# One G matmul per tile as two of 64 tokens by 164 columns, with a diagonal operand of half the width

**Profile.** One profiled execution on the slowest core, in us unless ns is written; L12 is line 12 of the kernel. 1 busy time (PEld: TensorE's weight loads), 2 busy tenths in 40 slices (PEclk: granted clock), 3 DMA queues, 4 the chain that ended last, 5 costly groups with the idle time before them and its releaser, 6 DMA issues.

```text
span 758.6 us, 12855 instructions
## 1 busy us (share of the span) xinstructions
PE 678.7 (89%) x2558; PEld 471.8 (62%) x2558; DVE 674.9 (89%) x1542; ACT 523.9 (69%) x1753; POOL 517.8 (68%) x443
## 2 busy tenths in 40 slices
PE   0478999999979989899899899898989999998998
PEld 0256667676655757576667667575757676774483
DVE  2559999999979999999799999999999999989291
ACT  1257777777666868777767768686777777887293
POOL 6457796878758697978678787969687875572000
PEclk9999999999989999999989999999999999997699
DMA  6451212222120212121211203131212111100000
GB/s 199 129 196 40 75 42 65 53 51 65 14 77 29 82 33 73 43 73 43 62 42 23 93 18 86 28 85 30 74 42 75 43 47 66 46 1 29 0 1 1
DMA packets 56679, 43.08 MB, mean 57 GB/s; under 512 B 37007, under 2 KB 40335, under 8 KB 56352
## 3 DMA queue, kind: packets, MB, share of 16 engines
q1 hardware_dynamic: 51488, 41.08, 17.9%
q0 software_dynamic: 5120, 1.32, 1.8%
HBM read 40.41 MB, written 1.97 MB: 56 GB/s over the span
## 4 chain that ended last, share of the span: by engine, by line
PE 37%; DVE 27%; issue 17%; DMA 6%; POOL 6%; SPq 3%; ACT 2%; DVEq 2%; ACTq 0%; POOLq 0%
DVE chain L426 13%; PE Y L507 8%; DVE chain L391 8%; PE Y L509 7%; PE Y L508 7%; DVE pairs L358 3%; POOL x0g L219 3%; PE X L478 3%; DMA pairs<-scratch 3%; POOL fold L256 3%; DVE pairs_lo L365 2%; SPq L187 2%; ACT scaled L317 2%; DMA scratch<-x0g 2%; DMA x0g<-in_table,rows_now 1%
## 5 line engine op out<-in xcount | busy, mean ns | idle before, releaser
L317 ACT ACTIVATE scaled<-Y,xtok 128x128 f32<-128x128 f32 x1536 | 421.9, 380 | 128.1 <-PE Y L509 110.0
L507 PE MATMUL Y<-k1lo,x1hi 128*128 128x512 f32 x640 | 293.0, 458 | 22.8 <-DVE chain L426 21.2
L509 PE MATMUL Y<-k1hi,x1lo 128*128 128x512 f32 x640 | 254.6, 398 | 0.0
L508 PE MATMUL Y<-k1hi,x1hi 128*128 128x512 f32 x640 | 253.8, 397 | 0.0
L219 POOL DMA_INDIRECT x0g<-in_table,rows_now x160 | 197.7, 1236 | 42.1 <-issue 37.5
L426 DVE SCALAR_TENSOR_TENSOR chain<-Y,xtok,chain 128x128 f32<-128x128 f32 x768 | 211.4, 337 | 5.0 <-PE Y L509 4.8
L256 POOL TENSOR_TENSOR fold<-fold,scaled 128x512 f32<-128x512 f32 x128 | 173.8, 1358 | 28.3 <-ACT scaled L317 18.1
L507 PEld LDWEIGHTS Y<-k1lo,x1hi 128*128 128x128 f32 x640 | 121.1, 189 | 91.0 <-DVE chain L426 51.8
L256 POOL TENSOR_TENSOR fold<-scaled 128x512 f32<-128x512 f32 x64 | 90.7, 1417 | 87.3 <-ACT scaled L317 63.4
L508 PEld LDWEIGHTS Y<-k1hi,x1hi 128*128 128x128 f32 x640 | 121.5, 190 | 38.8 <-issue 14.6
L509 PEld LDWEIGHTS Y<-k1hi,x1lo 128*128 128x128 f32 x640 | 121.2, 189 | 29.7
(11 more groups left out here) (77 smaller groups left out, 468.2 us busy)
## 6 DMA issues: line engine op xcount, KB each, us to landing
pairs<-scratch SPq DMA_DIRECT2D x112, 240.0 KB
A<-scratch SPq DMA_DIRECT2D x16, 240.0 KB
k1raw<-in_k SPq DMA_DIRECT2D x1, 2560.0 KB, 10.3
x0g<-in_table,rows_now POOLq DMA_INDIRECT x160, 2.7
k2s<-in_k SPq DMA_DIRECT2D x1, 2560.0 KB, 9.2
scratch<-x0g SPq DMA_DIRECT2D x96, 20.0 KB, 1.7
pairs<-in_w SPq DMA_DIRECT2D x3, 256.0 KB, 2.8
w2s<-in_w SPq DMA_DIRECT2D x1, 512.0 KB, 3.9
```

Of the source, the lines that this page charges most:

```text
L317: ins = nc.scalar.activation(scaled[:, rank(c) - 1, i * O:(i + 1) * O], Y[(NCH * tile + c) % YB][:, i * O:(i + 1) * O], ACT.Copy, scale=xt ...
L507: nc.tensor.matmul(y, hi[:, tok], k1lo[:, cols], start=True, stop=False)
L508: nc.tensor.matmul(y, hi[:, tok], k1hi[:, cols], start=False, stop=False)
L509: nc.tensor.matmul(y, lo[:, tok], k1hi[:, cols], start=False, stop=True).then_inc(s_y, 1)
```

**Timings so far.**

| what | value |
|---|---|
| times, median and range | 758.27 us, 753.87 to 759.46 |
| profiled execution | 760.51 us, its span 758.6 us |
| TensorE matmuls busy | 678.7 us, 89% |
| VectorE busy | 674.9 us, 89% |
| ScalarE busy | 523.9 us, 69% |
| GpSimd busy | 517.8 us, 68% |
| chain that ended last | TensorE 37%, VectorE 27%, issue 17%, DMA 6%, GpSimd 6% |

**Computes.**

```python
e = stack([tbl_f[ids[:, f]] for f in range(40)], axis=1)   # 512 x 40 x 16
x = e
for k in (k0, k1, k2):                                     # 128 outputs each
    x = einsum('bhd,bmd,ohm->bod', x, e, k)
    outputs.append(sum(x, axis=-1))                        # over d
z = concatenate(outputs, axis=1)                           # 512 x 384
h = concatenate([z, dense_ctx], axis=1)
h = maximum(h @ W_top1 + b_top1, 0)
h = maximum(h @ W_top2 + b_top2, 0)
y = h @ W_top3
```

**Modification.** The operand keeps 4 columns per embedding instead of 8: tokens 0 to 63 belong to samples 0 to 3 and tokens 64 to 127 to samples 4 to 7, and both halves use the same columns. Two matmuls, each of 64 tokens (64 of TensorE's rows) by 164 columns, write to two neighbouring banks, and one copy takes both out. The second of these banks is that of the transposes, which move to its end, and become matmuls by every third column of the identity. Two waits order the two users of that bank.

```diff
+HB = SB // 2
-        diag = [sb(f"diag{i}", [P, MH, SB]) for i in range(2)]
+        diag = [sb(f"diag{i}", [P, MH, HB]) for i in range(2)]
-        mask = sb("mask", [P, SB])
+        mask = sb("mask", [P, HB])
-        TR = bank("TR")
-        GB = bank("GB")
+        GB2 = ctx.enter_context(nc.psum_tensor("GB2", [P, 2, BANK], f32))
+        GB, TR = GB2[:, 0, :], GB2[:, 1, :]
@@ GpSimd
-                        xtok[slot % 2][:, j, :].unsqueeze(2).to_broadcast([P, M, SB]),
-                        mask[:, :].unsqueeze(1).to_broadcast([P, M, SB]), ALU.mult).then_inc(s_diag, 1)
+                        xtok[slot % 2][:, j, :].unsqueeze(2).to_broadcast([P, M, HB]),
+                        mask[:, :].unsqueeze(1).to_broadcast([P, M, HB]), ALU.mult).then_inc(s_diag, 1)
@@ ScalarE
-                    nc.scalar.activation(xtok[par][:, :, :], TR[:, 0:TPG * PR].rearrange(
-                        "p (j m k) -> p j m k", j=TPG, k=KC)[:, :, :, 0], ACT.Copy).then_inc(s_xtok, 1)
+                    nc.scalar.activation(xtok[par][:, :, :], TR[:, BANK - TPG * M:].rearrange(
+                        "p (j m) -> p j m", j=TPG), ACT.Copy).then_inc(s_xtok, 1)
-                    G[:, :, bass.ds((T + 1) * SB, SB)],
-                    GB[:, 0:MH * SB].rearrange("p (m b) -> p m b", b=SB), ACT.Copy).then_inc(s_Gout, 1)
+                    G[:, :, bass.ds((T + 1) * SB, SB)].rearrange("p m (h b) -> p h m b", h=2),
+                    GB2[:, :, 0:MH * HB].rearrange("p h (m b) -> p h m b", b=HB), ACT.Copy).then_inc(s_Gout, 1)
@@ TensorE
                     if slot >= 0:
                         pe.wait_ge(s_xtok, g)
+                        pe.wait_ge(s_Gout, TPG * (g - 1) + XTOK_AT // NCH + 1)
                     for j in range(TPG):
-                        ins = nc.tensor.transpose(TR[:, j * PR:(j + 1) * PR],
-                                                  A3[(slot + 1) % 2][0:PR, j * P:(j + 1) * P], ident[0:PR, 0:PR])
+                        ins = nc.tensor.matmul(TR[:, BANK - (TPG - j) * M:BANK - (TPG - j - 1) * M],
+                                               A3[(slot + 1) % 2][0:PR, j * P:(j + 1) * P],
+                                               ident[0:PR, 0:PR:KC], start=True, stop=True)
-            def make_G(T, buf):
+            def make_G(T, buf, xtok=None):
                 pe.wait_ge(s_merge, MERGE * (T + 3))
                 pe.wait_ge(s_diag, T + 2)
                 pe.wait_ge(s_Gout, T + 2)
-                nc.tensor.matmul(GB[:, 0:MH * SB], x2[buf][:, :], diag[buf][:, :, :].rearrange(
-                    "p m b -> p (m b)"), start=True, stop=True).then_inc(s_G, 1)
+                if xtok is not None:
+                    pe.wait_ge(s_xtok, xtok)
+                for h in range(2):
+                    rows = slice(h * (P // 2), (h + 1) * (P // 2))
+                    ins = nc.tensor.matmul(GB2[:, h, 0:MH * HB], x2[buf][rows, :], diag[buf][rows, :, :].rearrange(
+                        "p m b -> p (m b)"), start=True, stop=True)
+                ins.then_inc(s_G, 1)
...
-                            make_G(T - 1, (tile - 1) % 2)
+                            after_transposes = j >= XTOK_AT // NCH and not (last and slot == GPB - 1)
+                            make_G(T - 1, (tile - 1) % 2, u * GPB + slot + 1 + after_transposes)
@@ constants
-    mask = (np.arange(P)[:, None] // D == np.arange(SB)[None, :]).astype(np.float32)
+    mask = (np.arange(P)[:, None] // D % HB == np.arange(HB)[None, :]).astype(np.float32)
```

**Predicted.** The prediction took VectorE as the tightest engine, busy 118.53 of 120 us in the steady stretch. From 758 us it took off 4 for TensorE and 10 for VectorE beside GpSimd's operand, giving 744 us, range 730 to 758.

**Effect.** Faster: a run takes 3.0% less time than it did.

The changed kernel takes 733.04 us (728.69 to 735.69), the kernel before in the same comparison 756.07 us: a ratio of 0.970, interval 0.966 to 0.975, or 23 us less. The profiled execution took 735.69 us with a span of 733.9 us.

A forecast was written before the change was run, and what follows sets the result against it.

The forecast's parts named there:

- The term for VectorE: VectorE's merges beside GpSimd's diagonal operand: half of 0.96 us comes back in one tile of three, 10 us.
- The term for TensorE: G's matmul as two side-by-side halves, 0.25 us per tile, and transposes of 40 columns: 4 us credited, mostly off the limit.
- The forecast's worse case: At G, halves don't run side by side: TensorE pays 0.3 us more per tile, 19 us; kernel about 758 or 768 us.
- The new waits: TensorE's half matmuls wait on the token copy, transposes on the copy of G; both priced near zero.

**Why the prediction was right, and where its terms were off.**

The forecast was 744 us from 758, by 10 us through GpSimd's shorter operation and 4 us through TensorE. The kernel took 733.04 us, inside the range of 730 to 758. The direction and the engine were right, and so was the mechanism (GpSimd's operation that builds the diagonal operand stretches VectorE's additions beside it); both terms were off, in opposite directions. By one profile each, until VectorE's last addition into x2 the shorter operation gave 30.2 us and the rest of the change took 5.9 back. That the sum still fell into the range is in part luck.

**Main cause.** GpSimd's operation on half as many columns stops holding up VectorE. With the operand put back at 320 columns and everything else of the change left in, the kernel took 758.01 us against 757.30 before it (ratio 1.004, interval 0.999 to 1.008). With half of the operand written in the old kernel, and its one G matmul kept, it took 722.40 us (ratio 0.958, interval 0.948 to 0.968).

**The term for VectorE was mis-sized, at 10 us.** It was worked out as half of the 0.96 us that two of the merges (the additions that bring a tile's chunks together) lose beside one operand, in one tile of three, with the operation halved to 0.4 us. The operation fell only from 0.80 to 0.56 us, and those two merges still gave 22.8 us of VectorE's time. Most of the loss sat elsewhere: in the third merge, the one that writes x2, which the forecast did not look at. It needs 0.29 us and took 1.36 us in the mean, in three tiles of four beside the fold (GpSimd's sum of ScalarE's chunks) and in the fourth 2.48 us, through operand and fold together. Its mean fell to 0.41 us, which is 58.9 us less of VectorE's time in the steady stretch. Until the last of these merges, the shorter operation alone saved 30.2 us. A mean of 1359 ns for an addition of 128 columns, beside 691 ns for one of 256, stood in the profile before and was the sign. Where it meets the fold decides: begun 0.06 us behind the fold's start it took 1.38 us, begun 0.16 us ahead of it 0.29.

**It is not in proportion.** With three quarters of the columns written 26.3 of those 30.2 us were there already, though GpSimd's operation was only 0.13 us shorter per tile, some 8 us over 64 tiles. Cutting the operand almost to nothing took another 7 us off the changed kernel (9.2 until the last merge), where one for one with GpSimd's time it would have been about 19 (4 x 0.3 us x 16 groups). Which merges meet the fold repeats from group to group, and a small cut changes the pattern.

**It is mostly GpSimd's reading, and less its time.** With the old time kept, but nearly all of it filled by an operation that writes and reads nothing, 21.4 of the 30.2 us were still saved and the kernel took 738.95 us (ratio 0.979, interval 0.971 to 0.988). The Trainium skill, in "SBUF — State Buffer", section "Who interferes with whom", says that a VectorE instruction with two SBUF inputs contends with a GpSimd instruction that reads SBUF and not with one that only writes. This run agrees: an addition of 128 x 512 beside the fill took 0.69 us, where one beside the product of 320 columns had taken 1.22. One thing stays open. The merge of 2.48 us began 0.35 us ahead of the product of 320 columns, and alone it would have been over before that began. Why it got in neither before the product nor between it and the fold, no run here shows.

**The term for TensorE was wrong, at 4 us.** The forecast had the halves run side by side in half of the time, 0.25 us for 0.5, and the transposes shrink with their columns. The halves' passes do overlap, but G's slot grew from 0.55 to 0.68 us, with the weight loads idle 0.37 us ahead of the halves and 0.18 behind. (The forecast's worse case had put 0.3 us more per tile there.) The transposes took two passes each in place of one, and from their start to that of the next matmul went from 0.34 to 0.81 us per group. While VectorE was the limit all this cost nothing measurable (758.01 against 757.30 us with the operand back at 320 columns). With VectorE relieved it costs 0.23 us per group: 39.20 with the whole change, 38.97 with the one matmul and the old transposes, and half of the operand written. Which part of that is the halves' was not tried. The Trainium skill, in "TensorEngine Tiling (Array Packing)", section "Tiling Modes", says that a change of tiling mode drains TensorE. The two pauses around the halves fit that; no run here changes the mode by itself.

**The new waits were priced right, near zero.** In the changed kernel's waits nothing stands for the copies of the tokens or of G at this matmul, and TensorE's wait there for VectorE's x2 fell from 22.0 to 6.2 us.

**Why 23 us and not the 65.6 that VectorE lost.** The next engines are close behind. The waits before (total, times, longest, in us; 80 to 715 us):

```profile
DVE chain L426 <- PE Y L509: 5.3, 8, 1.0
```

and after (80 to 690 us):

```profile
DVE chain L427 <- PE Y L517: 25.7, 43, 1.0
...
DVE pairs L359 <- DMA pairs<-scratch: 20.4, 12, 2.3
```

VectorE now waits 25.7 us for TensorE's chunks and 20.4 us for products' data, a wait that has no line before, and in the stretch from 420 to 540 us TensorE is busy 116.36 of 120 us.

**Where the time came off.** One pass of the loop, four groups, went from 167.1 to 158.4 us. Three steady groups gave 3.4 us of it, and the group at the loop's edge 5.4 (46.2 to 40.8). By windows, the kernel before at that edge (length, busy us of TensorE, weight load, VectorE, ScalarE, GpSimd, clock, DMA, GB/s):

```profile
210.00:215.00 5.00, 0.97 (x3) 0.50 (x2) 3.32 (x6) 2.50 (x10) 2.85 (x2) 0.72 0.46 163
215.00:220.00 5.00, 5.00 (x15) 3.75 (x14) 4.20 (x13) 3.08 (x10) 2.43 (x2) 0.60 0.01 3
```

and after:

```profile
205.00:210.00 5.00, 3.75 (x16) 2.36 (x14) 3.92 (x8) 4.76 (x19) 2.25 (x2) 1.00 0.37 109
```

TensorE stood idle for 4.03 us before and then ran a while at the lower of its clocks (granted 0.72 and 0.60 in the two windows; a matmul took 0.63 us for 0.39). After the change it stood 1.25 us there and, up to 212.14 us, 0.94 and 0.49 more, and the granted clock stayed at 1.00. Why the edge's wait shrank so much was not tried by itself.

**What to carry to other kernels.**

When VectorE looks full, compare the durations of its additions by size: here one that took longer than a bigger one was waiting, and what GpSimd ran beside it said for what. Shortening a GpSimd operation can give more than the time that it loses (here 26.3 us, for some 8 us less of GpSimd's work) and can pay in a jump, so try a cut of it alone before anything else in the same idea. Splitting a TensorE matmul over rows for one short step between full-size matmuls can lengthen the slot, even when the halves overlap. And count the passes in the trace before fewer columns are credited: the transposes as matmuls had a third of the columns and twice the passes.

**What the runs showed of the hardware that was not expected.**

The hold-up goes both ways. An indirect gather on GpSimd took 2.53 us where VectorE ran five two-operand operations in a row from 295.04 to 297.71 us, and ended 0.03 us after them; those with fewer beside them took 0.94 to 1.95 us, 0.94 with none. And it is not all or nothing: ahead of a product of 160, 240 and 320 columns that began 0.34 or 0.35 us after it, the same merge took 0.42, 0.57 and 2.48 us, and 0.29 ahead of one of 8 or 20.
